# Context kept in x1's place, even value products made in the lags stage, correlation rows copied by ScalarE

**Profiler page.** How to read it: one execution, slowest core, us unless ns; L and a number is a source line. 1 busy time by engine, 2 the same in 40 slices (tenths; PEclk the granted TensorE clock), 3 DMA queues, 4 the chain that set the end, 5 groups by cost and what they waited for, 6 DMA issues and landing times. The chain is left out here.

```text
span 1257.8 us, 24331 instructions
## 1 busy us (share of the span) xinstructions
PE 1096.5 (87%) x5989; PEld 753.7 (60%) x5990; DVE 774.3 (62%) x1927; ACT 440.5 (35%) x852; POOL 745.5 (59%) x970
## 2 busy tenths in 40 slices
PE   5999667999999998599999999997339999999995
PEld 4777345666666665355666556654226777777773
DVE  2998438888888887377888887783232332333321
ACT  1455211222222222345666665644012333223321
POOL 1455236666656566365578888877525566556552
PEclk8999768999999999889999999999569999999997
DMA  5577241010101100335656666652013443433432
GB/s 177 176 228 225 87 125 34 17 34 17 33 17 33 58 9 1 93 72 148 177 156 150 161 171 154 147 157 64 22 23 63 66 68 63 63 63 60 63 63 27
DMA packets 107914, 112.17 MB, mean 89 GB/s; under 512 B 27223, under 2 KB 94808, under 8 KB 107592
## 3 DMA queue, kind: packets, MB, share of 16 engines
q1 hardware_dynamic: 83856, 82.98, 25.1%
q0 software_dynamic: 18752, 19.84, 9.8%
q10 hardware_dynamic: 5248, 8.65, 2.3%
HBM read 74.49 MB, written 36.54 MB: 88 GB/s over the span
## 5 line engine op out<-in xcount | busy, mean ns | idle before, releaser
L1487 DVE TENSOR_REDUCE c_negmax<-c_ps_s 128x2 f32<-128x512 f32 x256 | 164.4, 683 | 51.0 <-PE c_ps_s L1714 50.7
L2038 PE MATMUL e_ps_h<-w,e_xT 128*128 x568 | 182.4, 464 | 1.5 <-ACT e_xT L1936 1.5
L1023 PE MATMUL f_ps_h<-guT,b_qT 128*128 128x352 f32 x512 | 163.1, 473 | 3.8 <-ACT b_qT L873 3.7
L1454 ACT ACTIVATE c_probs<-c_ps_t 128x1024 f32<-128x1024 f32 x128 | 131.2, 1025 | 98.9 <-PE c_ps_t L1726 97.5
L1913 POOL DMA_INDIRECT out_dram<-e_y,e_row x71 | 112.3, 1582 | 67.3 <-DVE e_y L1979 35.3
L2038 PEld LDWEIGHTS e_ps_h<-w,e_xT 128*128 128x128 f32 x568 | 103.3, 192 | 48.6 <-issue 3.9
L1023 PEld LDWEIGHTS f_ps_h<-guT,b_qT 128*128 128x128 f32 x512 | 97.5, 195 | 58.2 <-issue 9.5
L1739 PE MATMUL c_ps_o<-c_probs,c_va 128*32 128x256 f32 x1024 | 122.4, 387 | 10.1 <-POOL c_probs L1298 9.8
L1907 POOL DMA_INDIRECT e_x<-x3n,e_idx x71 | 69.7, 982 | 83.8 <-DVE e_idx L1985 76.6
L1034 PE MATMUL f_ps_d<-dnT,f_hqT 128*128 128x256 f32 (+1 forms) x384 | 97.1, 395 | 19.5 <-DVE x L953 16.5
L2055 PE MATMUL e_ps_y<-w,e_gT 128*128 (+1 forms) x426 | 106.2, 386 | 4.5 <-DVE e_y L1979 4.5
(11 more groups left out here) (298 smaller groups left out, 2079.0 us busy)
## 6 DMA issues: line engine op xcount, KB each, us to landing
k_parts<-a_kp SPq DMA_DIRECT2D x16, 384.0 KB, 3.6
c_kst<-k_parts SPq DMA_DIRECT2D x32, 192.0 KB
q_parts<-c_qp SPq DMA_DIRECT2D x16, 384.0 KB, 8.5
c_qst<-q_parts SPq DMA_DIRECT2D x32, 192.0 KB
w<-in_L_ffn_w_dram ACTq DMA_DIRECT2D x8, 704.0 KB, 4.9
c_qst<-in_x_dram SPq DMA_DIRECT2D x16, 256.0 KB, 3.0
c_qst<-in_ctx_turned_dram SPq DMA_DIRECT2D x16, 256.0 KB, 3.4
c_qst<-in_ctx_heads_dram SPq DMA_DIRECT2D x16, 256.0 KB, 2.8
```

The lines of the kernel that those rows point to most:

```text
L1023: a = nc.tensor.matmul(ps_h[:, q, 0:HALF], qT[:, p, t, c], k.guT[:, c, q * HALF:(q + 1) * HALF], start=(c == 0), stop=(c == CH - 1))
L1454: nc.scalar.activation(probs[:, g % 4], ps_t[:].rearrange("p h (t s) -> p h t s", t=TT), ACT.Exp).then_inc(exp_done, 1)
L1487: nc.vector.tensor_reduce(negmax[:, h], ps_s[:, j].rearrange("p (t s) -> p t s", t=TT), X, ALU.max, negate=True).then_inc(max_done, 1)
L2038: m = nc.tensor.matmul(ps_h[:, p, q, 0:EF], xT[:, p, c], w1[:, bass.ds(off + (c * 2 * EF + q * EF), EF)], start=(c == 0), stop=(c == CH - 1))
```

**Old kernel.**

| what | us |
|---|---|
| median of three runs | 1260.73 |
| the profiled execution, its own time | 1259.87 |
| span of its trace | 1257.8 |
| busy: TensorE / VectorE / ScalarE / GpSimd | 1096.5 / 774.3 / 440.5 / 745.5 |
| mean granted TensorE clock | 0.940 of full speed |
| mean of one copy of correlation rows (L483, L484) | 0.42 and 0.28 |
| mean of one value add (L486) | 0.68 |
| the same for ScalarE's copy of a 128x256 product (L401) | 0.37 |

**Task.**

```python
# layer 0, xattn: x = layernorm(x); keys = values = ctx
q, k, v = (x @ Wq.T + bq), (ctx @ Wk.T + bk), (ctx @ Wv.T + bv)
corr = irfft(rfft(q) * conj(rfft(k)), n=L)           # correlation over the sequence
mean_value = corr.mean(axis=(heads, channels))        # one row of 256 lags for each batch
index = top_k(mean_value.mean(axis=0), 5)             # five lags, common to all batches
w = softmax(mean_value[:, index])
out = sum_i w[:, i] * roll(v, -index[i])              # then out @ Wo.T + bo, added to x
# afterwards: FP4-quantised feed-forward, window attention, top-2 experts
```

**Patch.**

- The context of every batch is loaded straight into the 512 columns of k.xr that belong to that batch, where x1 will stand later, and no longer into a pair of buffers of its own. Its loads no longer wait for the correlation of an earlier batch.
- In the correlation stage the value product is made for odd batches only, behind the correlation rows of the batch; VectorE adds the bias at the end of its odd step.
- The value products of the eight even batches (m is the number of the pair) are made in the lags stage: three ahead of the lag sums, one before the five lags are known, one behind the product that spreads the selection, three at the end, through a double buffer in PSUM. VectorE adds their bias there.
- The correlation rows are copied to y by ScalarE at the end of its step, no longer by VectorE.

```diff
--- before.py
+++ after.py
@@ -74,7 +74,18 @@
         sp.dma_start(self.xt[:, p], x[bass.ds(n, 1)].rearrange("b (t p) d -> p (b t) d", p=P)).then_inc(self.ld_x[p], 16)
 
     def load_ctx(self, sp, ctx_turned, n, p):
-        sp.dma_start(self.cT[:, p], ctx_turned[bass.ds(n, 1)].rearrange("b (c p) s -> p (b c) s", p=P)).then_inc(self.ld_c[p], 16)
+        sp.dma_start(self.xr[:, bass.ds(n * TT, TT)], ctx_turned[bass.ds(n, 1)].rearrange("b (c p) s -> p (b c) s", p=P)).then_inc(self.ld_c[p], 16)
+
+    def project(self, pe, n, ps):
+
+        for t in range(TT):
+            for c in range(CH):
+                m = self.nc.tensor.matmul(ps[:, t], self.xr[:, n * TT + c, t * P:(t + 1) * P], self.ov[:, c], start=(c == 0), stop=(c == CH - 1))
+        return m
+
+    def projected(self, n, ps):
+
+        return self.nc.vector.tensor_tensor(self.xr[:, bass.ds(n * TT, TT)], ps, self.obias[:].unsqueeze(1).to_broadcast([P, TT, D]), ALU.add)
 
     def load_heads(self, sp, ctx_heads, i, p):
         sp.dma_start(self.ck[:, p].rearrange("p h t -> p (h t)"),
@@ -233,7 +244,7 @@
 
     with ExitStack() as ctx:
         sb, psum, sem = allocators(nc, ctx)
-        xt, cT, ck, ld_x, ld_c, ld_k = k.xt, k.cT, k.ck, k.ld_x, k.ld_c, k.ld_k
+        xt, ck, ld_x, ld_c, ld_k = k.xt, k.ck, k.ld_x, k.ld_c, k.ld_k
         stats = sb("a_stats", [P, TT, 6])
         moments = sb("a_moments", [P, TT, 2])
         std = sb("a_std", [P, TT])
@@ -279,7 +290,6 @@
 
         ahead = lambda n, d: not isinstance(n, int) or n + d < B
         since = lambda n, d: not isinstance(n, int) or n >= d
-        project = lambda n: k.xr[:, bass.ds(n * TT, TT)]
         load = lambda eng, sems, i, p: eng.wait_ge(sems[p % 2], (i + p // 2) * 16 + 16)
 
         with nc.Block() as block:
@@ -294,8 +304,9 @@
                     sp.sem_inc(k.seen, 1)
                     k.load_heads(sp, ctx_heads, i, p)
 
-                def load_context(n, p):
-                    sp.wait_ge(y_done, n)
+                def load_context(n, i, p):
+                    after(sp, ld_c[p], i * 16)
+                    sp.sem_inc(k.seen, 1)
                     k.load_ctx(sp, ctx_turned, n, p)
 
                 def store_keys(n, i, p):
@@ -320,13 +331,13 @@
                 def step(i, p, n):
                     if ahead(n, 1):
                         load_rows(n + 1, 1 - p)
+                    load_context(n, i, p)
                     load_keys(n, i, p)
                     if since(n, 3):
                         store_keys(n - 3, i - 2 + p, 1 - p)
                         store_out(n - 3, i - 2 + p, 1 - p)
                     if since(n, 4):
                         skewed(n - 4, i - 2, p)
-                    load_context(n, p)
 
                 load_rows(2, 0)
                 for n in range(2, 6):
@@ -401,6 +412,12 @@
                         m = nc.scalar.activation(xnT[:, p, c], ps_x[:, c], ACT.Copy, accum_out=k.xsum[:, c, bass.ds(n, 1)])
                     m.then_inc(xT_out, 1)
 
+                def rows_out(n, i, p):
+                    act.wait_ge(y_done, n + 2)
+                    after(act, st_y[p], i * 16)
+                    nc.scalar.activation(y[:, p, 0:S], ps_y[:, 0:S], ACT.Copy)
+                    nc.scalar.activation(y[:, p, S:S + P], ps_y[:, 0:P], ACT.Copy).then_inc(y_out, 1)
+
                 def step(i, p, n):
                     key_high(n, i, p)
                     if ahead(n, 1):
@@ -410,7 +427,9 @@
                     key_middle(n, p)
                     if ahead(n, 2):
                         normed(n + 2, p)
-
+                    rows_out(n, i, p)
+
+                act.sem_inc(y_out, 1)
                 for n in range(2):
                     std_of(n)
                     normed(n, n)
@@ -477,18 +496,11 @@
                         stretch_weights()
                     if ahead(n, 2):
                         shift_of(n + 2, p)
-                    after(dve, st_y[p], i * 16)
-                    dve.sem_inc(w_scaled, 1)
-                    dve.wait_ge(y_done, n + 2)
-                    nc.vector.tensor_copy(y[:, p, 0:S], ps_y[:, 0:S])
-                    nc.vector.tensor_copy(y[:, p, S:S + P], ps_y[:, 0:P]).then_inc(y_out, 1)
-                    dve.wait_ge(v_done, n + 1)
-                    nc.vector.tensor_tensor(project(n), ps_v[:], k.obias[:].unsqueeze(1).to_broadcast([P, TT, D]),
-                                            ALU.add).then_inc(v_out, 1)
+                    if p == 1:
+                        dve.wait_ge(v_done, i + 1)
+                        k.projected(n, ps_v[:]).then_inc(v_out, 1)
 
                 dve.sem_inc(g_out, 1)
-                dve.sem_inc(y_out, 1)
-                dve.sem_inc(v_out, 1)
                 for n in range(2):
                     variance(0, n, n)
                     shift_of(n, n)
@@ -522,20 +534,17 @@
                         transposes(i, p + 1, n + 1)
 
                     pe.wait_ge(ld_c[p], i * 16 + 16)
-                    pe.wait_ge(v_out, n + 1)
-                    for t in range(TT):
-                        for c in range(CH):
-                            m = nc.tensor.matmul(ps_v[:, t], cT[:, p, c, t * P:(t + 1) * P], k.ov[:, c], start=(c == 0), stop=(c == CH - 1))
-                    m.then_inc(v_done, 1)
-
                     pe.wait_ge(g_out, n + 2)
                     pe.wait_ge(y_out, n + 1)
                     for a in range(TT):
                         for c in range(CH):
-                            turned = cT[:, p, c].rearrange("p (a s) -> p a s", a=TT)
+                            turned = k.xr[:, n * TT + c].rearrange("p (a s) -> p a s", a=TT)
                             m = nc.tensor.matmul(ps_y[:, 0:S], g[:, c, a * P:(a + 1) * P], turned[:, :, ::-1] if a == 0 else turned[:, ::-1, ::-1],
                                                  start=(a == 0 and c == 0), stop=(a == TT - 1 and c == CH - 1))
                     m.then_inc(y_done, 1)
+                    if p == 1:
+                        after(pe, v_out, i)
+                        k.project(pe, n, ps_v).then_inc(v_done, 1)
 
                 pe.sem_inc(y_done, 1)
                 for c in range(CH):
@@ -565,11 +574,12 @@
         e = sb("l_e", [B, S])
         twice = sb("l_twice", [B, 2, S])
         ps_m = k.ps_lag
-        ps_a = psum("l_ps_a", [1, 512])
-        ps_b = psum("l_ps_b", [B, 512])
+        ps_ab = psum("l_ps_ab", [B, 2, S])
+        ps_a, ps_b = ps_ab[0:1, 0], ps_ab[:, 1]
+        ps_v = psum("l_ps_v", [P, 2, TT, D])
         ps_w = psum("l_ps_w", [P, 2, 1024])
-        lag_ready, pe_done, mean_ready, sel_ready, z_ready, e_ready, w_ready, stored, w_turned, w_out = (
-            sem("l_" + n) for n in ("lag", "pe", "mean", "sel", "z", "e", "w", "stored", "w_turned", "w_out"))
+        lag_ready, pe_done, mean_ready, sel_ready, z_ready, e_ready, w_ready, stored, w_turned, w_out, v_done, v_out = (
+            sem("l_" + n) for n in ("lag", "pe", "mean", "sel", "z", "e", "w", "stored", "w_turned", "w_out", "v_done", "v_out"))
         CHUNKS = 3 * CH
         with nc.Block() as block:
             @block.sync
@@ -604,6 +614,12 @@
                                 m = nc.tensor.transpose(flat[0:n, f * P:(f + 1) * P], k.dn[:, c, f * P:f * P + n], k.ident[:])
                         m.then_inc(w_turned, 1)
 
+                def project(m):
+                    after(pe, v_out, m - 1)
+                    k.project(pe, 2 * m, ps_v[:, m % 2]).then_inc(v_done, 1)
+
+                for m in range(3):
+                    project(m)
                 for c in range(CH):
                     nc.tensor.matmul(ps_m[:, 0:S], k.xsum[:, c], k.qlag_wide[:, c], start=False, stop=False, skip_group_check=True)
                 for b in range(B - 4, B):
@@ -612,11 +628,15 @@
                 pe.wait_ge(k.w_settled, B // 2)
                 turn_weights(0, 1)
                 pe.wait_ge(mean_ready, 1)
-                nc.tensor.matmul(ps_a[:, 0:S], k.ones[0:B, 0:1], mean[:], start=True, stop=True).then_inc(pe_done, 1)
-                turn_weights(1, 4)
+                nc.tensor.matmul(ps_a, k.ones[0:B, 0:1], mean[:], start=True, stop=True).then_inc(pe_done, 1)
+                project(3)
+                turn_weights(1, 3)
                 pe.wait_ge(sel_ready, 1)
-                nc.tensor.matmul(ps_b[:, 0:S], k.ones[0:1, 0:B], sel[:], start=True, stop=True).then_inc(pe_done, 1)
-                turn_weights(4, CHUNKS)
+                nc.tensor.matmul(ps_b, k.ones[0:1, 0:B], sel[:], start=True, stop=True).then_inc(pe_done, 1)
+                project(4)
+                turn_weights(3, CHUNKS)
+                for m in range(5, B // 2):
+                    project(m)
 
             @block.scalar
             def _(act):
@@ -632,17 +652,23 @@
                             nc.scalar.activation(k.dnT[0:P // 2, FCH - 1, c * P:(c + 1) * P], src[0:P // 2, FCH - 1],
                                                  ACT.Copy).then_inc(w_out, 1)
 
-                weights_out(0, 4)
```

(19 more changed lines are left out.)

**Estimate beforehand.** It took VectorE and TensorE as nearly full in the correlation stage, with a loop through both and ScalarE holding a pair at 12.9 to 13.0 us. Terms -8 + 6.5, about -1.5, gave 1259 us, range 1250 to 1268.

**After the run.** New time over old: 1.0071, so slower.

The changed kernel took 1270.49 us (median of four runs, 1267.1 to 1273.85), the kernel before 1260.3 us beside it: a ratio of 1.0071 with a 95% interval of 1.0047 to 1.0096. The medians lie 10.2 us apart; by the ratio the change made the kernel slower by about 9 us. The profiled execution took 1267.1 us itself, the fastest of the four; its span is 1265.0 us, 7.2 us longer than the span before.

The account below looks back on a forecast made before the run.

Parts of the forecast that it names:

- a gain of 8 us in the correlation stage: Correlation stage: 5 us from seven pairs of batches at about 0.7 each, plus 3 us from the last pair.
- a loss of 6.5 in the lags stage: Lags stage: about 3 us up to the end of the lag sums, plus 3 to 4 us behind the softmax.
- The failed step: Correlation stage: with less GpSimd contention in VectorE's even step, about 0.7 us less for each of seven pairs, 5 us.
- the loop that holds a pair: Correlation stage: a_g to a_shift, normalisation and transposes take 7.03 us; with TensorE's work behind, 12.9 to 13.0 us.
- The forecast of 12.5: Correlation stage: a pair of batches takes 12.5 us if VectorE's even step has less contention with GpSimd; 13.19 before.
- The last pair: End of the correlation stage: the last pair has no normalisation to wait for and gives 3 us.
- The part up to the end of the lag sums: Lags stage: three products (5.7 us) ahead, sums about 2.6 at full clock instead of 5.28; costs about 3 us.
- The part behind the sums: Lags stage behind the softmax: products (7.6 us) run past the mixing weights' arrival, GpSimd fills start late; costs 3 to 4.
- the prediction's other side: Pair stays at 13.0 us, first lags-stage products at half clock, time near 1268 us; slower as a whole had 0.31.

**Why the prediction was wrong.**

The prediction was 1259 us, a gain of 8 us in the correlation stage against a loss of 6.5 in the lags stage. The kernel took 1270.49 us. The loss came near its forecast size, 5.4 us; of the gain 0.7 us came.

**The main cause.** Eight value products were moved from a stage in which they cost next to nothing into one in which they count. In the correlation stage TensorE waits anyway, so taking eight products of 1.9 us out of it saved 0.7 us (111.5 to 110.9 us). In the lags stage TensorE had been waiting for the mixing weights; with the eight products it is the last engine to finish, and the stage grew from 21.4 to 26.8 us. With all the products back in the correlation stage, and the other parts of the change kept, the kernel took 1260.03 us, 0.9999 of the kernel before. Its profile reaches the first mixing 130.5 us after the first product into a_ps_g, where the changed kernel needs 137.7: that is most of the 9 us that the change cost.

**The failed step: 0.7 us for each of seven pairs of batches.** The prediction saw the loop that holds a pair, through VectorE's even step (from a_g to a_shift), ScalarE, and the rest of the pair on TensorE, at 12.9 to 13.0 us. That part was right: the five pairs at full clock took 13.0 us on average, each of them its even step plus 7.32 us (5.23 gave 12.55, 6.46 gave 13.78). The forecast of 12.5 then needed an even step of 5.2 us, and expected it from less contention with GpSimd. That was the error: over six pairs the even step took 5.69 us on average, after 5.61 before. With a stretch at half clock in one pair, the six pairs took 79.60 us after and 79.51 before. The contention did not lessen, it moved to other operations of the same step. Before, the weights' product for gu (0.56 us by itself) took 1.35 to 1.55 us in all six pairs. After, it did so in two pairs; in two the product for dn took 1.29 us instead of 0.33, and in two the operation on a_w_inv 1.12 and 0.65 instead of 0.18. One even step before, then one after (POOL is GpSimd, DVE VectorE):

```profile
86.76 1.16 POOL L357 TENSOR_TENSOR a_kp<-a_ckres,a_kp 128x512 bf16<-128x512 f32 x1 [0.84 <-ACT a_kp L384]
86.83 1.50 DVE L454 TENSOR_TENSOR a_w_val<-gu,a_w_inv 128x384 f32<-128x384 f32 x1
88.25 0.33 DVE L454 TENSOR_TENSOR a_w_val<-dn,a_w_inv 128x176 f32<-128x176 f32 x1
```

```profile
86.40 1.57 POOL L368 TENSOR_TENSOR a_kp<-a_ckres,a_kp 128x512 bf16<-128x512 f32 x1 [0.84 <-ACT a_kp L395]
86.40 0.56 DVE L473 TENSOR_TENSOR a_w_val<-gu,a_w_inv 128x384 f32<-128x384 f32 x1
86.88 1.29 DVE L473 TENSOR_TENSOR a_w_val<-dn,a_w_inv 128x176 f32<-128x176 f32 x1
```

The Trainium skill, page "SBUF — State Buffer", section "Who interferes with whom", says that a VectorE instruction with two inputs in SBUF contends with a GpSimd instruction that reads SBUF, and that the second of the two blocks until the first is done. The trace agrees: after, the product for dn took 1.29 us instead of 0.33 and ended at 88.17, 0.2 us behind GpSimd's subtraction. With GpSimd's two subtractions cut to a sixteenth of their columns, which leaves out a part of the computation, the even step took 4.78 us on average and the pair 12.10, again 7.32 more; that stage was 8.1 us shorter and the kernel took 1261.44 us, 0.9996 of the kernel before, with the slow lags stage in it. So the size of the forecast gain was there to be had, but behind GpSimd and not behind the work that was taken away.

**The loop is not the only limit.** With the odd product moved ahead of the transposes, out of the loop, the pair stayed at 13.06 us: VectorE, stretched by GpSimd, had no slack towards TensorE any more, and over six pairs it stood idle for another 5.2 us until GpSimd had scaled the weights. With that and the short subtractions together it was 11.89 us, and the wait was then for the store of the key parts. The three lengths of a pair lie within 1.4 us of each other.

**The last pair: 3 us were expected, 0.9 came.** The last correlation did begin 3.5 us earlier. But the stage ends with the store of its rows and their skewed read. The store went out 1.9 us after the rows were copied, behind two other transfers of SyncE, the skewed read of the batch before and the store of the key parts; the lags stage began 16.87 us after the last pair's a_ps_g instead of 17.74.

**The lags stage: 6.5 us were expected, 5.4 came.** Both terms were off, in opposite directions, so the near sum is partly luck. The part up to the end of the lag sums cost 4.5 us and not 3 (9.7 us against 5.2, since the clock was at half for a part of the three products). With the same three products at full clock, in the kernel whose rows VectorE copied, they took 5.34 us instead of 7.00. The part behind the sums cost 1.0 us (17.1 against 16.2) and not 3 to 4: most of the five products there fitted into time in which TensorE had waited, above all for the mixing weights. The order did not matter: with no product ahead of the sums and six at the end the stage took 26.35 us and the kernel 1270.46 us. What counted is TensorE's work in the stage and the barrier behind it.

**What the forecast had no term for.** TensorE's waits at the transposes grew from 4.1 to 11.0 us over six pairs, and after some of them its clock was at half for a short stretch (0.53 of full speed over 2.4 us in the changed kernel's profile; a correlation of 3.19 us instead of 1.97). One pair of six was hit there, three of six in the profile with no product ahead of the sums, none before; beside its even step a pair that was hit took 1.6 to 1.7 us more than the others. Of the 7.2 us in the profiled span 4.7 stand at the first mixing, and 3.0 come up in the window attention stage, whose code is the same; that stage scattered from 295.0 to 298.0 us over eight profiles, and whether any of it belongs to the change stays open. The median run was 3.4 us slower than the profiled one, and no profile shows where.

**What the prediction's other side had.** The case in which the pair stays at 13.0 us and the first products in the lags stage run at half clock was named, at 1268 us. That is what happened (13.0 us at full clock; a granted clock of 0.76 over the first three products), with the waits' half-clock stretches and the scatter of a later stage on top.

**What to carry to other kernels.**

Ahead of taking work from a full engine, ask which loop sets the period and whether that work is on it: here 1.9 us per pair left TensorE and 2.1 us left VectorE (the row copies of two batches and one add), and the period fell by 0.25 us at most (13.25 to 13.0 at full clock), because the loop ran through both engines and ScalarE, and through single operations that wait for GpSimd. A stage with idle time on an engine is a place for more work only up to the moment at which that engine becomes the last one at the barrier; count all of the work there, not its place. And an engine left with short waits can lose clock as well: here one pair of six lost 1.6 us that way.

**What the runs showed of the hardware.**

- A VectorE operation of 0.16 us (the shift, on 128x2 elements) lasted 0.88 us while a GpSimd subtraction of 1.30 us ran, and the two ended at 81.15 and 81.14 us in the changed kernel. It stood in the odd step, behind which VectorE waits for TensorE, so it cost nothing there. The profile counts the wait as busy time of VectorE, so a full VectorE may hold waits. With the subtractions short, VectorE was busy for 50.18 of 69 us where 57.12 were counted in the changed kernel, although more batches went by.
- TensorE's granted clock fell to about half (1.2 of 2.4 GHz) after a wait of 1.86 us in the correlation stage; after waits of 2.19 and 2.11 us in the same stage it did not. In the profile with no product ahead of the lag sums it fell after waits of 2.64, 1.72 and 1.90 us. So the length of the last wait alone does not tell whether it falls.
